# The largest value of the gated row: four quarter reductions between the products, in place of one reduction at the head of the slot

### Which function is being tuned?

```python
def _act_quant(x):
    scale = 127.0 / jnp.clip(jnp.max(jnp.abs(x), axis=-1, keepdims=True), 0.0001, None)
    y = jnp.clip(jnp.round(x * scale), -128, 127) / scale
    return x + jax.lax.stop_gradient(y - x)

def _linear_bit(x, w, g):
    xq = _act_quant(_rmsnorm(x, g))
    wq = _ternary_quant(w)
    return jnp.einsum('bsd,od->bso', xq, wq)
swish = jax.nn.silu(_linear_bit(x, w1, g1))
x_v = _linear_bit(x, w2, g2)
h = swish * x_v
return _linear_bit(h, w3, g3)          # h: 2048 tokens x 2048; the max is over its row times g3
```

### What does the change do?

Step 0 now reduces four partial values, columns 8 to 11 of `w_sum`, and stands after the four products, ahead of `prepare_steps(3)`. The partial values come from `part_size`, a reduction of 512 columns of the previous tile's `u3`, issued after each product; in slot 15 all four follow the first product. No other engine's program changes.

```diff
--- before.py
+++ after.py
@@ -1493,7 +1493,7 @@
         ht_done, htc_done, o_done, res_done = sem("ht"), sem("htc"), sem("o"), sem("res")
         out_done = [sem(f"out{i}") for i in range(2)]
         HIDDEN_STEPS, ROOT3_STEPS = 4, 11
-        last_step, last_squared = sem("last_step"), sem("last_squared")
+        last_step, last_squared, size_part = sem("last_step"), sem("last_squared"), sem("size_part")
         LAST_PARTS, LAST_STEPS = ((0, 2), (2, 3), (3, 4)), 20
 
         def sums_of(t):
@@ -1817,9 +1817,8 @@
                 if step:
                     wait(dve, hid_step, HIDDEN_STEPS, t, step)
                 if step == 0:
-                    wait(dve, u3_ready, NQ, t, NQ)
-                    ins = dve.tensor_reduce(size3[:, :], u3[:, t[1] % 2, :], AX.X, ALU.max,
-                                            apply_absolute_value=True)
+                    wait(dve, size_part, NQ, t, NQ)
+                    ins = dve.tensor_reduce(size3[:, :], k["w_sum"][:, 8:12], AX.X, ALU.max)
                 elif step == 1:
                     wait(dve, root3_step, ROOT3_STEPS, t, ROOT3_STEPS)
                     ins = dve.tensor_scalar(top3[:, :], size3[:, :], rb, 1e-4, ALU.mult, ALU.max)
@@ -1833,6 +1832,13 @@
                                       ).then_inc(deq3_done, 1)
                     return
                 ins.then_inc(hid_step, 1)
+
+            def part_size(t, n):
+                at = slice(n * DIM, (n + 1) * DIM)
+                wait(dve, u3_ready, NQ, t, n + 1)
+                wait(dve, hid_step, HIDDEN_STEPS, t)
+                dve.tensor_reduce(k["w_sum"][:, 8 + n:9 + n], u3[:, t[1] % 2, at], AX.X, ALU.max,
+                                  apply_absolute_value=True).then_inc(size_part, 1)
 
             def product(t, n):
 
@@ -1908,23 +1914,28 @@
 
                 if t[1] == TILES:
                     return
-                hidden_steps(0)
                 for n in range(NQ):
                     if exists(t):
                         product(t, n)
+                    if exists(u) and t[1] < TILES - 1:
+                        part_size(u, n)
                     if n in (0, 2) and t[1] < 6:
                         statistics(4 + 2 * t[1] + n // 2)
                     if n:
                         prepare_steps(n - 1)
                     if n == 1 and exists(tile(t, -3)):
                         result(tile(t, -3))
+                    if t[1] == TILES - 1 and n == 0:
+                        for part in range(NQ):
+                            part_size(u, part)
                     if t[1] == TILES - 1 and n == 1:
-                        hidden_steps(1, 2, 3, 4)
+                        hidden_steps(0, 1, 2, 3, 4)
                     if t[1] == TILES - 1 and n >= 2:
                         last_sizes(t, 2 * (n - 2), n).then_inc(last_step, 1)
                 if t[1] == TILES - 1:
                     last_hidden(t)
                     return
+                hidden_steps(0)
                 prepare_steps(3)
                 hidden_steps(1)
                 prepare_steps(4)
```

### Where does the old version spend its time?

The page is one execution under the profiler, slowest core; times in us unless marked ns, Lnnn a source line. Parts: engine busy times, 40 slices in busy tenths (PEclk is TensorE's granted clock), DMA queues, the critical chain, the costliest instruction groups (busy, mean ns, idle before and its releaser), DMA issues.

```text
span 1566.5 us, 29186 instructions
## 1 busy us (share of the span) xinstructions
PE 1446.4 (92%) x8704; PEld 1053.2 (67%) x8726; DVE 1274.7 (81%) x2569; ACT 1192.3 (76%) x2923; POOL 615.1 (39%) x887
## 2 busy tenths in 40 slices
PE   6774899999999999999999999999999997688998
PEld 2553677777777777777777777777777775344444
DVE  7333698988988989889898898898988887888785
ACT  2443997788787887888878888888788786577887
POOL 6330123333333333333333333333333335677774
PEclk6886999999999999999999999999999998889999
DMA  4126754344344343433434444344433437200000
GB/s 141 41 80 217 222 172 129 111 129 123 121 123 124 121 128 113 126 123 120 125 118 131 120 131 116 123 121 124 129 116 128 123 115 271 79 15 14 28 21 35
DMA packets 101083, 182.00 MB, mean 116 GB/s; under 512 B 16080, under 2 KB 25296, under 8 KB 99216
## 3 DMA queue, kind: packets, MB, share of 16 engines
q1 hardware_dynamic: 99648, 175.94, 36.0%
q0 software_dynamic: 1280, 4.20, 0.9%
HBM read 164.50 MB, written 15.60 MB: 115 GB/s over the span
## 4 chain that ended last, share of the span: by engine, by line
PE 43%; DVE 22%; ACT 8%; issue 8%; DMA 6%; POOL 3%; DVEq 0%; SPq 0%; ACTq 0%; POOLq 0%
PE p_proj L933 18%; PE p_o L933 9%; DVE conv L1302 6%; DMA e_row<-ecum_scratch 5%; PE p_w L1584 4%; PE p_y L981 4%; PE p_y L983 3%; PE p_s L997 2%; PE p_xt L991 2%; ACT m_t L1075 2%; DVE y L1337 2%; DVE conv L1289 2%; DVE h_next L1353 2%; DVE ff_h L1843 1%; ACT sw L1675 1%
## 5 line engine op out<-in xcount | busy, mean ns | idle before, releaser
L933 PE MATMUL p_proj<-x_hi,wi_hi 128*128 128x512 f32 x768 | 238.3, 432 | 29.8 <-DVE conv L1306 15.6
L1075 ACT ACTIVATE m_t<-cum_row,cum_col 128x128 f32<-128x128 f32 x764 | 242.8, 390 | 11.6 <-PE p_y L983 8.0
L1401 POOL TENSOR_TENSOR g_lo<-gate,g_hi 128x256 fp32r<-128x256 f32 x192 | 148.2, 772 | 216.8 <-issue 99.4
L1302 DVE SCALAR_TENSOR_TENSOR conv<-p_proj,half,conv 128x511 f32<-128x511 f32 (+2 forms) x288 | 214.7, 746 | 8.0 <-ACT conv L1110 1.2
L933 PE MATMUL p_proj<-x_lo,wi_hi 128*128 128x512 f32 x768 | 209.8, 395 | 0.0
L933 PE MATMUL p_proj<-x_hi,wi_lo 128*128 128x512 f32 x768 | 209.0, 394 | 0.0
L1421 POOL TENSOR_TENSOR h_dec<-h_next,e_row 128x256 f32<-128x256 f32 x95 | 80.5, 847 | 271.6 <-DVE h_next L1353 271.6
L933 PEld LDWEIGHTS p_proj<-x_hi,wi_hi 128*128 128x128 f32 x768 | 139.2, 191 | 69.6 <-DVE conv L1306 22.8
L1346 DVE TENSOR_TENSOR c_dec<-e_row,c_t 128x512 f32<-128x512 f32 x190 | 131.2, 691 | 58.7 <-DMA e_row<-ecum_scratch 58.4
L1392 POOL TENSOR_TENSOR y_acc<-y_acc,sq 128x256 f32<-128x256 f32 x178 | 131.5, 739 | 106.2 <-ACT sq L1100 97.8
L933 PEld LDWEIGHTS p_proj<-x_lo,wi_hi 128*128 128x128 f32 x768 | 145.4, 189 | 33.8
(11 more groups left out here) (233 smaller groups left out, 2939.9 us busy)
## 6 DMA issues: line engine op xcount, KB each, us to landing
cum_row<-cum_scratch SPq DMA_DIRECT2D x191, 256.0 KB, 3.2
e_row<-ecum_scratch SPq DMA_DIRECT2D x190, 256.0 KB, 3.5
stage<-in_w_in SPq DMA_DIRECT2D x48, 256.0 KB, 3.7
acc<-in_w_ffn SPq DMA_DIRECT2D x12, 1024.0 KB, 7.9
stage<-in_w_ffn SPq DMA_DIRECT2D x48, 256.0 KB, 4.1
stage<-in_w_out SPq DMA_DIRECT2D x24, 256.0 KB, 3.2
tern_scratch<-piece SPq DMA_DIRECT2D x46, 128.0 KB, 1.8
tern<-tern_scratch SPq DMA_DIRECT2D x11, 512.0 KB, 11.0
```

What stands on the lines that cost most here:

```text
L933: last = pe.matmul(out, w[c], x[c], start=(p == 0 and c == 0 and not begun), stop=(p == len(passes) - 1 and c == len(w) - 1 and not more))
L1075: ins = act.activation(m_t[:, (s + 1) % 2, h, :], cum_of(g, s + 1)[:, h, :], ACT.Relu, scale=-1.0, bias=cum_col[:, at, h:h + 1])
L1302: dve.scalar_tensor_tensor(out=cv[:, back:], in0=p_proj[j % 2][:, 0:SEQ - back], scalar=half[:, 6 * j + tap:6 * j + tap + 1], in1=cv[:, ba ...
L1401: pool.tensor_tensor(g_lo[:, (s - 1) % 2, :, :], gate[:, :, :], g_hi[:, (s - 1) % 2, :, :], ALU.subtract).then_inc(glo_done, 1)
```

### How long did it take before?

| | |
|---|---|
| median of three runs | 1572.7 us (1572.23 to 1576.4) |
| profiled execution | 1568.38 us, span 1566.5 us |
| busy, PE / DVE / ACT / POOL | 92% / 81% / 76% / 39% |
| L1821, one reduction of 2048 columns | 15 times, median 2276 ns |
| L1843, one product | 0.75 us |
| mean granted TensorE clock | 0.961 |

### What did the forecast say?

A VectorE and ScalarE loop was taken to set each feed-forward slot, about 12.4 us. Added 1.6 to 2.2 us a slot, taken as 1.9, times 13 slots is 25 us: 1598 us predicted, range 1588 to 1608 us.

### Did it help?

Slower: a run takes 1.2% more time than it did.

The kernel after takes 1594.51 us (median of four runs, 1592.67 to 1596.23) against 1573.88 us (1572.23 to 1576.4) for the kernel before in the same comparison: 20.6 us more, ratio 1.0125, 95% interval 1.0107 to 1.0142. It is slower, inside the range that was given, and by less than the 25 us of the sum.

A forecast was written before the change was run, and what follows sets the result against it.

The forecast's parts named there:

- Taking it from the head gives nothing back: Slot head, after slot 1: VectorE's 2.27 us reduction runs beside ScalarE's activations, with 1.56 us still idle, so removal gains nothing.
- the one way to a faster kernel that was named: Slot head: its reduction holds the loop, 2.27 us earlier in 13 slots, about 1565 us; chance 0.03 of over 0.3% faster.
- A quarter costs 0.60 us: Between VectorE's products: a 512-column reduction takes about 0.67 us, of which 0.07 overlaps its neighbour; four are 2.4 us.
- Less 0.94 us idle: VectorE's idle time, 0.17 us before the third product and 0.77 before the fourth, is subtracted from the quarters' 2.4 us.
- About 0.15 us for the reduction of the four partial values: In each slot, reducing the four partial values adds about 0.15 us, estimated from the other tiny operations.
- The second input multiplication falls behind GpSimd, 0.6 us: Between the products: quarters push the second L1785 behind GpSimd's multiplication, 1.38 us instead of 0.74, about 0.6 us more.
- 1.9 us, times 13 slots, is 25 us: Slots 2 to 14 of the feed-forward stage: each grows 1.6 to 2.2 us, taken as 1.9, together 25 us.
- fewer idle times can absorb the quarters in the slots with statistics: Slots 2 to 5: two statistics use VectorE's idle time, so absorption of the quarters is smaller there; no size given.
- Slot 1 gains 2.2 us and pays about as much: Slot 1, where the chain of waits holds the head reduction: 2.2 us gained by its removal, about as much paid.
- The last slot, said to cost under 1 us: Last slot: four quarters after the first product delay the second product, worth under 1 us.

### Why was the prediction right, and which of its terms were not?

**The main cause.** The four quarter reductions cost because of where they stand: between VectorE's products (its four multiplications that make `h` in a slot) and ahead of the reduction of the inputs' sizes, where ScalarE and the next slot wait for VectorE. With all four back at the head of the slot, still as four instructions, the kernel took 1569.89 us beside 1568.23 us for the kernel before (ratio 1.0012); between the products they make it 1.0125. A steady slot (slots 9 to 12, which are alike) grew by 1.94 us, from 12.42 to 14.36 us, and its parts add up from the timelines: three quarter reductions of 0.59 us ahead of the fourth product are 1.77 us, less 1.10 us of room that VectorE had there; 0.65 us by which VectorE's second multiplication for the inputs of a later tile is held behind GpSimd's multiplication, and 0.05 us on the first; and 0.58 us for the fourth quarter, ahead of the reduction that makes the inputs' sizes. That is 1.95 us.

**"Taking it from the head gives nothing back": right.** In the kernel before, with the reduction cut to 8 of its 2048 columns, the kernel took 1567.42 us, ratio 0.9995 (0.9983 to 1.0007), and VectorE's idle time before the first product went from 1.56 to 3.69 us. ScalarE's chain of scaled inputs, scaled hidden row and silu ends that wait. This also settled the one way to a faster kernel that was named, that the head reduction holds the loop and some 1565 us come out.

**"A quarter costs 0.60 us": right.** 0.67 us long, 0.59 us from start to start. With the fourth left out the steady slot fell from 14.36 to 13.77 us and the kernel from 1.0125 to 1.0085 of the one before: that quarter stands ahead of the inputs' reduction, and in a steady slot it hides nowhere. In slots 1 to 4 and 6 it was worth only 0.42 to 0.46 us. In slot 4, for one, it also shifts the small steps behind it against GpSimd's instructions: two of them took 0.23 and 1.00 us without it and 0.85 and 0.22 us with it.

**"Less 0.94 us idle": the room was 1.10 us.** The idle readings 0.17 and 0.77 us count from the end of the instruction before, but a VectorE instruction that waits for nothing starts about 0.08 us ahead of that end (a product from 1498.65 to 1499.40 us, the quarter behind it from 1499.32). Counted from start to start the room was 0.25 and 0.85 us.

**"About 0.15 us for the reduction of the four partial values": nothing.** It takes 0.14 us, but the next small step starts 1.24 us after the start of the inputs' reduction with it and without it. It needs that reduction's values, and the small one fits in between.

**"The second input multiplication falls behind GpSimd, 0.6 us": right in slots 7 to 13, turned round in 1 to 5.** It took 1.38 us in place of 0.74. With the third quarter moved behind it, it took 0.74 us again and the steady slot fell to 13.72 us. The Trainium skill, page "SBUF — State Buffer", section "SBUF: two separate sides", says that VectorE and GpSimd share one port pair as an exclusive lock, that a VectorE operation with two SBUF inputs takes it against a GpSimd operation that reads SBUF, and that the later one blocks. The trace agrees: the multiplication, of two SBUF inputs, ended 0.55 us after GpSimd's own had ended, while the quarters, of one input, kept 0.67 us beside it; and where it had started first, in the kernel before, GpSimd's took 1.71 us in place of 1.27. In slots 4 and 5 a statistic (a VectorE instruction for the layer norm of later tiles, in slots 0 to 5) stands in front of it. There the wait was present before the change (1.38 us) and the quarter pushed the multiplication nearly past it (0.78 us); the first one, 0.79 us before, took 1.38 us instead, so these two cancel. Their growth from first to fourth product is 1.52 us (6.11 to 7.63 us): three quarters, 1.77 us, less a room of only 0.25 us.

**The step that failed: "1.9 us, times 13 slots, is 25 us".** The size for one slot was right (1.94 us in a steady one), partly by luck: 1.9 was taken as the middle between 1.6 without and 2.2 with the wait behind GpSimd. That wait was there, which by the prediction's own terms makes 2.2; the room was 0.16 us larger and the partial values 0.15 us cheaper, and that brings it to 1.9. What was wrong is that every slot pays it. For slots 2 to 14 the sum has 24.7 us and the two traces show 20.2. Nine of the slots (4, 5 and 7 to 13) grew by 2.04 us on average, 18.4 us. Slots 2, 3 and 6 grew by only 0.52, 0.69 and 0.60 us, and slot 14 by 0.01 us.

- *Slots 1 to 3.* In the kernel before, the third product waited 1.29, 2.57 and 1.09 us there for a silu that waited for TensorE. TensorE's granted clock in these slots was 0.83 to 0.89, between its levels of 1.2 and 2.4 GHz, after slot 0 in which it had been busy 8.45 of 12.78 us. Its first eight matrix multiplications of slot 3 took 2.81 us, and the first seven in the trace of slot 2 3.19 us, where eight took 1.89 us later in slot 2; in slot 4, at a clock of 1.00, the third product waited only 0.17 us. In slots 1 and 2 the third product still waits for silu after the change (1.04 and 1.37 us), so the first two quarters hide there; the third quarter pushes the second input multiplication out of GpSimd's way (from 1.38 to 0.79 us and from 1.65 to 1.15 us), which pays for nearly all of it. In slot 3 the quarters use up waits of 1.09 and 0.28 us. This is read from the two traces; no run took these waits away.
- *Slot 6.* In the kernel before, the third and fourth products had 0.81 and 0.75 us idle ahead of them, and in neither kernel did an input multiplication meet GpSimd's: from first to fourth product it is 5.71 us before and 5.74 after. The 0.60 us lie behind the fourth product. With the fourth quarter left out the slot was 0.45 us shorter, so most of it is that quarter.
- *Slot 14.* No inputs are left to prepare in it. Without the two input multiplications VectorE had 1.48 and 1.42 us idle ahead of the third and fourth products, 0.29 and 0.83 us of it are left after the change, and there is no inputs' reduction for the fourth quarter to delay. A full 1.9 us had been counted for this slot.

The prediction did say that fewer idle times can absorb the quarters in the slots with statistics. That fits slots 4 and 5 and not 1 to 3.

**"Slot 1 gains 2.2 us and pays about as much": 0.13 and 0.44 us.** The head reduction was on the chain of waits there, but silu was due at almost the same time: with the reduction gone the first product of slot 1 came 12.65 us after that of slot 0 in place of 12.78, and had waited 1.97 us for silu. The two sizes were both too high and cancelled, which is luck. The last slot, said to cost under 1 us, cost 0.15.

So 20.2 us in slots 2 to 14, 0.44 in slot 1, 0.15 in slot 15, less 0.13, is 20.7 us, and the stage grew by 20.65 us. The direction and the mechanism of a steady slot held; the number was 4 us high because one steady slot was taken for all.

### What carries over to other kernels?

A wait that an engine has at one point of a loop is not room at another: first look which wait ends last at the place that the work leaves, and how much idle time stands at each place that it goes to. Work that goes between the producer and its consumer on the loop's own chain (here ahead of the inputs' size reduction) is paid in full. Before one steady iteration is multiplied by their number, look through the first and last ones: other waits there, such as for TensorE at a lower clock, or less work in the last iterations, can hide the new work.

### What did the runs show that had not been expected?

- The order of two VectorE instructions, the quarter reduction (0.67 us) and the input multiplication (0.74 us alone), decides 0.64 us in a steady slot (14.36 or 13.72 us), by whether the one with two SBUF inputs starts before or after GpSimd's multiplication; the same swap costs 0.63 and 0.70 us in slots 4 and 5. Over the stage it gave back 1.0 us (245.05 to 244.03 us).
- The granted TensorE clock was 0.88 in slots 8 and 13 of the kernel after, and 0.90 and 0.89 in slots 4 and 5, where the kernel before had 1.00 from slot 4 to the end. In slots 4 and 5 no product waited for silu, so it cost nothing that shows. Slots 8 and 13 took 14.68 and 14.73 us in place of 14.36: some 0.7 us of the 20.6 are the clock's. TensorE had been busy 12.03 of 14.36 us in slots 7 and 12, ahead of the two falls; it was busy as much in slots 9, 10 and 11, and the slots behind those had 1.00. Such a slot is not peculiar to the change: the kernel with all quarters at the head had 0.88 in slot 7, which took 14.10 us in place of 12.43, and the kernel with the head reduction cut to 8 columns had 0.89 in slot 4, which took 15.83 us in place of 14.55. Nothing was run to tell why it falls in one slot and not another.
- Slot 6 is an irregular one in both kernels, since GpSimd comes late out of its roots. Two of VectorE's small steps, of two columns each, took 1.17 and 1.00 us there before the change, and two of them 1.20 and 1.18 us after it, where they take about 0.2 us in a steady slot; GpSimd was multiplying at that time in both kernels (4.95 us from 1436.42 us before, 5.30 us from 1445.60 us after).
